# Routing steps spread over the slots of three turns, and the gate and up weights of an expert block in two transfers

### What is the reference?

```python
def _L0_ffn_ref(x, gate_w, gate_b, up_w, up_b, gp_w, gp_b, down_w, down_b):
    ...
    scores = jax.nn.softmax(xf @ gate_w.T + gate_b, axis=-1)
    top_w, top_idx = lax.top_k(scores, K)
    if NORM_TOPK:
        top_w = top_w / (top_w.sum(-1, keepdims=True) + 1e-20)
    comb = jnp.zeros((N, E), xf.dtype).at[jnp.arange(N)[:, None], top_idx].add(top_w)

    def step(acc, p):
        uw, ub, gw, gb, dw, db, w = p
        h = jax.nn.silu((xf @ gw.T + gb) * (xf @ uw.T + ub))
        return (acc + w[:, None] * (h @ dw.T + db), None)
    ...
xn = _layernorm(x, axis=-1)
x = x + _L0_attn_ref(xn, ...) + _L0_ffn_ref(xn, ...)
```

### What was edited?

In VectorE's program the routing steps leave the end of the first and the second turn and stand in the slots of the first, second and third turn; the third turn gets code of its own. The pieces are those of before, with the picks ahead of the differences of the logits. The list of blocks is made in a buffer that lies elsewhere. As the slots of the rows are known in the third turn, GpSimd scatters one tile first and then seven in each turn. In the experts, the gate and up weights of a block are loaded as two transfers with a semaphore each: the front (four of the seven chunks) when the front parts of the block two before are made, the rest when all its parts are. Between the two SyncE issues the down weights of the block two before and the rows of the block before.

```diff
@@ -84,12 +84,12 @@
...
-SEGMENTS = dict(lead=LEAD, first=FIRST, second=TURN, mid=TURN, last=LAST, tail=TAIL)
+SEGMENTS = dict(lead=LEAD, first=FIRST, second=TURN, third=TURN, mid=TURN, last=LAST, tail=TAIL)
 assert all(len(uses) % 2 == 0 for uses in SEGMENTS.values())
...
 Turn = namedtuple("Turn", "seg g f")
-LEADING, OPENING, SECOND, CLOSING, TRAILING = Turn("lead", 0, 0), Turn("first", 0, 0), Turn("second", 1, 0), Turn("last", NG - 1, NG - 2), Turn("tail", NG, NG - 1)
+LEADING, OPENING, SECOND, THIRD, CLOSING, TRAILING = Turn("lead", 0, 0), Turn("first", 0, 0), Turn("second", 1, 0), Turn("third", 2, 1), Turn("last", NG - 1, NG - 2), Turn("tail", NG, NG - 1)
...
-ROUTE_EXP, ROUTE_PICKS = 15, 16
+ROUTE_PICKS, ROUTE_EXP = 14, 16
 ROUTE_SLOTS = 24
-SCATTER_FIRST, SCATTER = 4, 6
+SCATTER_FIRST, SCATTER = 1, 7
...
-        rb = by_tile(sm[:, 1].rearrange("p h c -> p (h c)")[:, 0:NB * E])
+        rb = by_tile(h1[:, :, :].rearrange("p k c -> p (k c)")[:, 0:NB * E])
...
+        gu_rest_loaded = sems("gu_rest_loaded_0 gu_rest_loaded_1")
...
-            with eng.Fori(0, NG - 3) as f:
-                turn(Turn("mid", f + 2, f + 1))
+            turn(THIRD)
+            with eng.Fori(0, NG - 4) as f:
+                turn(Turn("mid", f + 3, f + 2))
             turn(CLOSING)
...
-            def load_record(dst, records, b, loaded):
+            def record_of(b):
 
                 e = sp.value_load(blk_e[0:1, ds(b, 1)], min_val=0, max_val=E - 1)
                 new = sp.value_load(blk_e[0:1, ds(b + NB, 1)], min_val=0, max_val=1)
-                sp.dma_start(dst, records[ds(e, 1)].rearrange("o p w -> p (o w)"), cond=new).then_inc(loaded, 16)
-
-            def load_gu(b, p, wait=True):
+                return e, new
+
+            gu_front, gu_rest = slice(0, (FCH - GA) * GUC), slice((FCH - GA) * GUC, GUW)
+
+            def load_gu_front(b, p, wait=True):
+                e, new = record_of(b)
+                if wait:
+                    sp.wait_ge(gu_split, (b - 2) * FCH + (FCH - GA))
+                    settle(sp)
+                sp.dma_start(raw_gu[:, p, gu_front], gu_rec[ds(e, 1), :, gu_front].rearrange("o p w -> p (o w)"), cond=new).then_inc(gu_loaded[p], 16)
+
+            def load_gu_rest(b, p, wait=True):
+                e, new = record_of(b)
                 if wait:
                     sp.wait_ge(gu_split, (b - 1) * FCH)
-                settle(sp)
-                load_record(raw_gu[:, p], gu_rec, b, gu_loaded[p])
+                    settle(sp)
+                sp.dma_start(raw_gu[:, p, gu_rest], gu_rec[ds(e, 1), :, gu_rest].rearrange("o p w -> p (o w)"), cond=new).then_inc(gu_rest_loaded[p], 16)
 
             def load_rows_of(b, p, wait=True):
...
             def load_dw(b, p, wait=True):
+                e, new = record_of(b)
                 if wait:
                     sp.wait_ge(dw_split, (b - 1) * DV)
                     settle(sp)
                     sp.wait_ge(dw_split_pool, (b - 1) * (FCH - DV))
                 settle(sp)
-                e = sp.value_load(blk_e[0:1, ds(b, 1)], min_val=0, max_val=E - 1)
-                new = sp.value_load(blk_e[0:1, ds(b + NB, 1)], min_val=0, max_val=1)
                 whole, tail = slice(0, DWW - D), slice(DWW - D, DWW)
                 for at, of, cs in ((slice(0, P), slice(0, P), whole), (slice(0, WIN), slice(0, WIN), tail), (slice(WIN, P), slice(0, WIN), tail)):
                     sp.dma_start(raw_dw[at, p, cs], dw_rec[ds(e, 1), of, cs].rearrange("o p w -> p (o w)"), cond=new).then_inc(dw_loaded[p], 16)
 
...
                 if wait:
                     sp.wait_ge(z_ready, (b - 1) * FCH)
                 settle(sp)
-                load_record(bias[:, p], bi_rec, b, bi_loaded[p])
+                sp.dma_start(bias[:, p], bi_rec[ds(e, 1)].rearrange("o p w -> p (o w)"), cond=new).then_inc(bi_loaded[p], 16)
             def turn(at):
                 b, n = m_use("Y3", at)
...
             for b in range(2):
-                load_gu(b, b, False)
+                load_gu_front(b, b, False)
+                load_gu_rest(b, b, False)
             turn(CLOSING)
...
             load_bias(0, 0, False)
             load_bias(1, 1, False)
             load_dw(1, 1, False)
-            load_gu(2, 0)
+            load_gu_front(2, 0)
+            load_gu_rest(2, 0)
             wait_dense_done(sp)
             store_last()
             load_rows_of(2, 0)
+            load_gu_front(3, 1)
+            load_gu_rest(3, 1)
             load_bias(2, 0)
+
             def load_block(b, p):
-                load_gu(b, p)
-                load_dw(b - 1, 1 - p)
-                load_rows_of(b, p)
-                load_bias(b, p)
+                load_gu_front(b, p)
+                load_dw(b - 2, p)
+                load_rows_of(b - 1, 1 - p)
+                load_gu_rest(b, p)
+                load_bias(b - 1, 1 - p)
             with sp.Fori(0, (NF - 4) // 2) as i:
-                load_block(i * 2 + 3, 1)
                 load_block(i * 2 + 4, 0)
-            for b in range(NF - 1, NB):
+                load_block(i * 2 + 5, 1)
+            for b in range(NF, NB):
                 load_block(b, b % 2)
+            load_dw(NB - 2, NB % 2)
+            load_rows_of(NB - 1, (NB - 1) % 2)
+            load_bias(NB - 1, (NB - 1) % 2)
             load_dw(NB - 1, (NB - 1) % 2)
...
@@ -702,8 +723,8 @@
             serve(0)
             rank_rows()
             serve(1)
+            pool.wait_ge(xs_filled, 16 * FILLS)
             slots_of_rows()
-            pool.wait_ge(xs_filled, 16 * FILLS)
             pool.wait_ge(weights_ready, 1)
             scatter(0, SCATTER_FIRST)
             with pool.Fori(0, NG - 4) as i:
...
                 if c == FCH - GA:
-                    act.wait_ge(gu_loaded[p], through(b, p, 16))
+                    act.wait_ge(gu_rest_loaded[p], through(b, p, 16))
                     if not isinstance(b, int) or b >= 2:
                         act.wait_ge(gu_full, (b - 1) * FCH)
...
-            def route_first():
-                pick_top(logits, r1[0], spare_mask)
-                pick_index(spare_mask, r1[1])
-                pick_select(one1, r1[1])
-                link(nc.vector.scalar_tensor_tensor(masked_logits[:, :, :], one1[:, :, :], -3e38, logits[:, :, :], ALU.mult, ALU.add))
-                pick_top(masked_logits, r1[2], spare_mask)
-
-            def route_second(c):
-                if c == 0:
+            def route_first(j):
+                if j == 0:
+                    pick_top(logits, r1[0], spare_mask)
+                    pick_index(spare_mask, r1[1])
+                elif j == 1:
+                    pick_select(one1, r1[1])
+                    link(nc.vector.scalar_tensor_tensor(masked_logits[:, :, :], one1[:, :, :], -3e38, logits[:, :, :], ALU.mult, ALU.add))
+                elif j == 2:
+                    pick_top(masked_logits, r1[2], spare_mask)
+                elif j == 3:
                     pick_index(spare_mask, r1[3])
-                elif c == 1:
+                else:
                     pick_select(one2, r1[3])
-                elif c == 2:
-                    dve.wait_ge(xw_split, 3)
-                    link(nc.vector.tensor_tensor(less_top[:, :, :], logits[:, :, :], spread(r1[0][:, :], big), ALU.subtract))
-                elif c == 3:
-                    link(nc.vector.tensor_tensor(r1[5][:, :], r1[2][:, :], r1[0][:, :], ALU.subtract))
-                    assert steps[0] == ROUTE_EXP
-                elif c == 4:
-                    link(nc.vector.tensor_tensor(picks[:, :, :], one1[:, :, :], one2[:, :, :], ALU.add))
-                    assert steps[0] == ROUTE_PICKS
+
+            def route_picks():
+                dve.wait_ge(xw_split, 3)
+                link(nc.vector.tensor_tensor(picks[:, :, :], one1[:, :, :], one2[:, :, :], ALU.add))
+                assert steps[0] == ROUTE_PICKS
+                link(nc.vector.tensor_tensor(less_top[:, :, :], logits[:, :, :], spread(r1[0][:, :], big), ALU.subtract))
+                link(nc.vector.tensor_tensor(r1[5][:, :], r1[2][:, :], r1[0][:, :], ALU.subtract))
+                assert steps[0] == ROUTE_EXP
 
...
-            def summed(src, dsts):
-                for n, dst in enumerate(dsts):
-                    ahead = 1 << n
-                    link(nc.vector.tensor_tensor(dst[:, ahead:E], src[:, ahead:E], src[:, 0:E - ahead], ALU.add))
-                    link(nc.vector.tensor_copy(dst[:, 0:ahead], src[:, 0:ahead]))
-                    src = dst
+            def summed_step(src, dst, ahead):
+                link(nc.vector.tensor_tensor(dst[:, ahead:E], src[:, ahead:E], src[:, 0:E - ahead], ALU.add))
+                link(nc.vector.tensor_copy(dst[:, 0:ahead], src[:, 0:ahead]))
 
...
             def route_pairs():
-                summed(pairs, r8[1:4])
+                for src, dst, ahead in ((pairs, r8[1], 1), (r8[1], r8[2], 2), (r8[2], ends, 4)):
+                    summed_step(src, dst, ahead)
```

(86 more changed lines are left out.)

### What did one profiled run look like?

How to read it: one execution, slowest core, us unless ns; L and a number is a source line. 1 busy time by engine, 2 the same in 40 slices (tenths; PEclk the granted TensorE clock), 3 DMA queues, 4 the chain that set the end, 5 groups by cost and what they waited for, 6 DMA issues and landing times.

```text
span 1081.2 us, 28579 instructions
## 1 busy us (share of the span) xinstructions
PE 1021.6 (94%) x8622; PEld 944.6 (87%) x8622; DVE 844.6 (78%) x1962; ACT 816.4 (76%) x1983; POOL 735.0 (68%) x1038
## 2 busy tenths in 40 slices
PE   4897988999999999989999999999999999999996
PEld 3675767888888888879999999999999999999996
DVE  6568787767676767667889988988898899987773
ACT  7766756687878787867888888888888788886674
POOL 4705237275757575623688998888898888887774
PEclk9999998999999999999999999999999999999688
DMA  9980010021212111415421222246324532366641
GB/s 305 324 262 1 26 64 18 25 79 44 73 49 73 49 49 49 179 42 160 152 68 30 33 35 39 39 124 200 73 30 101 136 73 35 96 204 205 209 147 42
DMA packets 62395, 106.49 MB, mean 98 GB/s; under 512 B 8961, under 2 KB 51457, under 8 KB 60161
## 3 DMA queue, kind: packets, MB, share of 16 engines
q1 hardware_dynamic: 48496, 86.83, 24.9%
q0 software_dynamic: 13840, 18.96, 9.4%
HBM read 128.55 MB, written 35.59 MB: 152 GB/s over the span
## 4 chain that ended last, share of the span: by engine, by line
PE 42%; POOL 24%; issue 15%; DVE 8%; DMA 5%; ACT 5%; POOLq 1%; SPq 0%; DVEq 0%; ACTq 0%
POOL ht L751 14%; PE bank L1556 9%; PE bank L1558 8%; PE bank L1557 8%; POOL dw_s L741 5%; PE bank L1657 4%; DMA out_dram<-ys,dest 4%; POOL out_dram L763 3%; PE bank L1683 3%; PE bank L1647 3%; PE bank L1692 2%; DVE h_l L1285 1%; ACT pt L857 1%; PE bank L1703 1%; ACT sm L852 1%
## 5 line engine op out<-in xcount | busy, mean ns | idle before, releaser
L1556 PE MATMUL bank<-xt_h,gu_s 128*128 128x256 f32 (+3 forms) x1014 | 291.2, 287 | 1.9 <-DVE hf L1438 1.5
L1557 PE MATMUL bank<-xt_l,gu_s 128*128 128x256 f32 (+3 forms) x1014 | 289.2, 285 | 0.0
L1558 PE MATMUL bank<-xt_h,gu_s 128*128 128x256 f32 (+3 forms) x1014 | 288.5, 285 | 0.0
L751 POOL TENSOR_TENSOR ht<-hf,ht 128x256 fp32r<-128x256 f32 (+3 forms) x266 | 230.5, 878 | 39.4 <-ACT ht L981 29.0
L1407 DVE TENSOR_TENSOR gu_s<-raw_gu,gu_s 128x512 fp32r<-128x512 f32 (+1 forms) x273 | 198.1, 747 | 2.1 <-ACT gu_s L988 1.8
L1556 PEld LDWEIGHTS bank<-xt_h,gu_s 128*128 128x128 f32 (+1 forms) x1014 | 195.8, 193 | 2.4 <-DVE gu_s L1407 1.6
L1558 PEld LDWEIGHTS bank<-xt_h,gu_s 128*128 128x128 f32 (+1 forms) x1014 | 195.9, 193 | 0.0
L1557 PEld LDWEIGHTS bank<-xt_l,gu_s 128*128 128x128 f32 (+1 forms) x1014 | 195.4, 193 | 0.0
L969 ACT ACTIVATE gs<-bank,bias 128x256 f32<-128x256 f32 (+1 forms) x234 | 105.4, 452 | 81.7 <-PE bank L1558 75.9
L763 POOL DMA_INDIRECT out_dram<-ys,dest x71 | 120.3, 1694 | 54.1 <-POOL ht L751 30.7
L852 ACT ACTIVATE sm<-sm,least 128x256 f32<-128x256 f32 x256 | 127.0, 501 | 26.5 <-DVE least L1227 26.4
(11 more groups left out here) (222 smaller groups left out, 2617.0 us busy)
## 6 DMA issues: line engine op xcount, KB each, us to landing
raw_gu<-in_gu_dram SPq DMA_DIRECT2D x39, 1648.0 KB
raw_dw<-in_dw_dram SPq DMA_DIRECT2D x39, 768.0 KB
xr<-xs_dram SPq DMA_DIRECT2D x32, 258.0 KB
xs_dram<-zrec SPq DMA_DIRECT2D x5, 1548.0 KB, 15.3
raw_dw<-in_dw_dram SPq DMA_DIRECT2D x78, 64.0 KB
xwin<-xt_dram SPq DMA_DIRECT2D x7, 640.0 KB, 4.4
xt_dram<-xt SPq DMA_DIRECT2D x8, 512.0 KB, 5.3
xres<-in_x_dram SPq DMA_DIRECT2D x8, 512.0 KB, 3.5
```

The source lines that it names most:

```text
L751: nc.gpsimd.tensor_tensor(low, hf[0:m, ring(c), 0:n], ht[0:m, p, 0, c, 0:n].bitcast(F32), ALU.subtract).then_inc(h_split, 1)
L1556: nc.tensor.matmul(dst, lhs[0], rhs[0], start=start, stop=False)
L1557: nc.tensor.matmul(dst, lhs[0], rhs[1], start=False, stop=False)
L1558: return nc.tensor.matmul(dst, lhs[1], rhs[0], start=False, stop=stop)
```

### How long did it take before?

| | before |
|---|---|
| median of 3 runs (lowest to highest) | 1083.82 us (1083.06 to 1084.24) |
| time of the profiled execution | 1083.94 us |
| its span | 1081.2 us |
| TensorE busy | 1021.6 us (94%) |
| VectorE busy | 844.6 us (78%) |
| ScalarE busy | 816.4 us (76%) |
| GpSimd busy | 735.0 us (68%) |
| GpSimd's 64 scatters of rows (L679) | 63.8 us busy, 52.5 us idle before them |
| loads of gate and up weights (raw_gu) | 39 issues of 1648.0 KB |

### What was expected?

Bounds: TensorE behind VectorE's small steps in the dense turns; weight loads and the clock after stalls in the last seven expert blocks. 1083.8 − 12 − 8 = 1064, said as 1066 us, 1053 to 1079 in 8 cases of 10.

### Faster or slower?

The edit saved 2.5% of the run time.

The changed kernel takes 1056.68 us (median of 4 runs, 1055.29 to 1057.38) where the kernel before takes 1083.44 us beside it: a ratio of 0.9754, 95% interval 0.9737 to 0.9771.

A forecast was written before the change was run, and what follows sets the result against it.

The forecast's parts named there:

- 12 for routing: Ends of turns one and two: moving routing steps into slots gains about 12 us of the 20.8 they cost.
- 8 for the weights: Last seven expert blocks: asking earlier for the first four weight chunks gains 8 us of 13.1 lost.
- the 2 us that it took off the gain at the end: Whole kernel: forecast raised from 1064 to 1066 us, as slots rarely absorb all.
- The estimate that slots absorb most of routing's cost: First three turns: of 20.8 us, 4 return in the first and 5 in turns two and three; about 12 gained.
- 20.8 us: Ends of turns one and two: cost of routing against undisturbed turns of 54.5 us, a slow clock after it included.
- 13.1 us: Last seven expert blocks: VectorE's weight waits of 1.85 and 2.55 us plus clock losses of 5.0 and 3.7 us.
- a wait on GpSimd: Between the first weight load and the slow stretch: may hold the clock down alone, so 8 of 13.1 us taken.
- The way to the other side: Slots and expert blocks: the 20 us return, GpSimd is crowded, rows stall TensorE; about 1088 us, slower 0.09.
- the cost of routing returns in the slots: Slots of the dense turns: if VectorE is the bound there, the 20 us return.
- expert rows queued behind weights stall TensorE: Expert blocks: rows now queued behind weights stall TensorE; part of the case for about 1088 us.
- GpSimd is crowded by the later slot numbers: Dense turns: later slot numbers crowd GpSimd, though its seventh tile, about 5 us a turn, should fit 8.3 idle.

### Why was the prediction right in direction, and where its sizes failed?

The prediction said 1066 us, 1053 to 1079, faster with a chance of 0.86; measured were 1056.7. Direction and range held. The gain in its sum was too small in all of its three terms: 14.4 us were won up to the end of the last turn, where it had 12 for routing; 11.4 in the expert blocks, where it had 8 for the weights; and the 2 us that it took off the gain at the end answered to nothing.

**The main cause, routing: its steps left the one place in a turn where TensorE waits on VectorE.** At the end of a turn TensorE's GELU layer waits for ScalarE's h, which waits for VectorE's h_l, which queued behind routing; the second product in the next turn waits for the last h_l itself. TensorE's waits from 84 to 180 us, the kernel before and then the changed one (in us: total, times, longest; the first two of each list):

```profile
PE bank L1556 <- ACT h L875: 7.4, 2, 3.7
PE bank L1556 <- DVE h_l L1285: 3.8, 1, 3.8
```

```profile
PE bank L1732 <- DVE x L1290: 2.6, 1, 2.6
PE bank L1585 <- DVE k L1226: 0.7, 1, 0.7
```

The 11.2 us are gone, and what is left is not routing. From x2t_l, at the end of a turn, to the first pt copy of the next, VectorE took 19.9 and 23.7 us; the changed kernel takes 15.2 and 14.0:

```profile
105.75 0.68 DVE L1257 COPY pt<-bank 128x512 f32<-128x512 f32 x1
...
162.04 0.68 DVE L1257 COPY pt<-bank 128x512 f32<-128x512 f32 x1
```

The changed kernel's last turn ends 14.4 us earlier, and with the routing part alone, the loads as before, the kernel took 1067.3 us against 1086.1 beside it, with the last turn ending 13.7 us earlier in its profile. The estimate that slots absorb most of routing's cost was right in kind and too careful in size: of 20.8 us it gave back 4 in the first turn and 5 in the next two. Measured were 3.2 us in the first turn, though two profiles with nothing changed up to there already differ by 1.8 (87.4 and 89.2), and 57.5 + 54.6 − 2 × 54.5 = 3.1 us in the next two, where 54.5 us is a turn without routing.

**What the steps cost at either place.** VectorE's small steps are not small beside GpSimd. An addition of 4 columns took 2.54 us at the end of the second turn, beside a GpSimd subtraction that began just before it and ended with it; in the changed kernel's slots, where GpSimd has finished and waits for the slots of the rows, it takes 0.16. VectorE and GpSimd of the kernel before, then VectorE of the changed one:

```profile
154.83 2.54 DVE L1131 TENSOR_TENSOR zrec<-zrec 128x4 f32<-128x4 f32 x1
```

```profile
154.65 2.69 POOL L585 TENSOR_TENSOR xw_l<-xwin,xw_h 128x1152 fp32r<-128x1152 f32 x1
```

```profile
179.00 0.16 DVE L1150 TENSOR_TENSOR zrec<-zrec 128x4 f32<-128x4 f32 x1
```

The Trainium skill, page "SBUF — State Buffer", section "Who interferes with whom", says that the port pair which VectorE and GpSimd share is an exclusive lock, and that a VectorE instruction with two inputs in SBUF contends with a GpSimd instruction that reads SBUF. The trace agrees: the addition ends at 157.37 us and GpSimd's subtraction at 157.34. Yet keeping GpSimd away from these steps gains nothing by itself: in the kernel before with GpSimd held until the uninterrupted routing steps at the turn's end were done, the stretch of these steps shrank by 3.6 and 4.9 us and the time stayed at 1085.0 us against 1085.5. GpSimd's work then met the h_l steps behind them (2.56 us for 0.69), and TensorE's waits for h and h_l were 11.2 us as before. As this moved the contention and didn't remove it, how much of the 14.4 us is the place alone and how much the contention at that place stays open.

**The weights: right that asking earlier helps, wrong in what the late request costs.** The step that failed is the price of 8 us. It was a part of 13.1 us: VectorE's two waits for the gate and up weights (raw_gu) in the 128-row blocks, 4.4 us, and the slow clock in two windows of 10 us behind them, 8.7; a wait on GpSimd was named as a doubt. VectorE's waits were not TensorE's: TensorE was idle for 3.0 us in these blocks before and for 3.4 after. The slow clock was more, about 14.0 us over the whole stage. And the 256-row blocks, which gave 3.0 us, had no term.

Nor are VectorE's waits the main thing by the runs. With the new routing, splitting the transfer without asking earlier took the waits for raw_gu away and gave 2.1 us (1067.3 to 1065.2 us), not told from noise; asking for the front while the block two before is still being split gave 9.7 (1067.3 to 1057.6 us), even with VectorE waiting for both parts. What falls with the earlier request and not with the split is GpSimd's wait for its scatters of result rows to land: 12.7 us in the kernel before, 15.7 with the transfer split but asked for late, 2.6 in the changed one.

In the 256-row blocks this wait is nearly all of the gain, by a run of its own: with the late, split loads and two chunks more for the scatters to land, the kernel took 1059.8 us for 1065.2 (about 2 us of this lie ahead of the last turn's end, where nothing was edited). GpSimd's wait fell from 5.6 us to nothing in these blocks, and the stage from 448.7 to 445.4 us; 444.8 is what the early request takes in the three profiles that have it. What TensorE itself waited for there is GpSimd's part of the down weights (dw_s): its weight loads waited 2.6 us for it, and 0.3 with the later copy (1.7 in the kernel before, none with the change). VectorE's waits for GpSimd's ht don't tell it, as they stayed at 17 us while the stage became shorter. Why the waits end sooner beside an early request is only argued: the 624 KB that are now asked for at a block's end, when the scatters go out, were 1648. In the traces the median time from a scatter's issue to its landing is much the same (3.9 us before, 3.8 after); the longest is 7.8 and 6.7.

In the 128-row blocks, 8.4 us, the gain is clock: TensorE's idle time hardly changed, but its granted clock rose from 0.86 to 0.95. The two slow stretches of the kernel before have different stalls ahead of them. Before the longer one TensorE waited 0.93 and 0.48 us for GpSimd's dw_s, with the second wait ending at 998.0 us; before the shorter one 1.48 us for VectorE, up to 1045.6 us, just after VectorE's wait of 2.55 us for raw_gu. The windows of the two blocks (columns: stretch and its length in us, busy us of TensorE's matmuls, its weight loads, VectorE, ScalarE and GpSimd, granted clock, DMA share, GB/s):

```profile
997.70:1014.60 16.90, 16.64 (x85) 16.65 (x86) 10.92 (x21) 9.39 (x27) 12.24 (x23) 0.55 0.62 191
...
1039.10:1054.00 14.90, 13.42 (x92) 13.31 (x92) 10.26 (x21) 9.36 (x27) 10.65 (x18) 0.77 0.32 94
```

A level of 0.50 is 1.2 of 2.4 GHz. Not every such stall has a slow stretch behind it: in the changed kernel one of 1.37 us has, and one of 1.02 us has none. The stage also differs between profiles of the same loads: 99.7, 100.3 and 95.5 us in three kernels with the loads of before, against 91.3, 91.7 and 91.0 in the three with the early request; 8.4 us is one pair of these. How much of it belongs to the weights and how much to the scatters stays open: the split, late loads, without a wait for raw_gu, took 93.8 us, and with more time for the scatters, 8.1 us of GpSimd's wait left and two waits for raw_gu back (3.1 us), 93.7. That 8 us had been forecast for just these blocks is thus partly luck.

**The way to the other side was partly real.** The prediction had named three dangers: that the cost of routing returns in the slots, that expert rows queued behind weights stall TensorE, and that GpSimd is crowded by the later slot numbers. Of routing's cost about 6 us came back, as told above. TensorE did wait for rows, 2.4 us in two waits with the change, and the clock averaged 0.73 from 990 to 1000 us behind one of them; it was outweighed. That the new order of the loads is the cause is not shown: with the routing part alone and the loads of before, TensorE waited 1.5 us in two for rows. GpSimd was not overcrowded: the tile more left it 2.1 to 3.5 us of idle time a turn where it had 8.3.

### What carries over to other kernels?

Work that no one waits for soon belongs where its engine idles, not behind the last step of a stage whose next step is already awaited; read the cost of its place as the stage's length against an undisturbed one, as the slow clock is then counted too. A load that no engine waits for can still cost: look at what else moves by DMA at that moment, such as a scatter whose landing another engine needs. In a stage of short blocks, price a stall by the granted clock of the stretch behind it rather than by its own length, and look at the stage in several profiles, as the same loads gave 95.5 to 100.3 us here.

### What did the runs show of the hardware that was not expected?

A VectorE addition of 4 columns that takes 0.16 us alone took 2.54 us, to the end of a GpSimd instruction beside it; keeping the two apart in one place (3.7 us for 7.3) moved the delay to the next (h_l 2.56 us for 0.69), and the time stayed the same. And in the 128-row blocks the difference of 8.4 us is granted clock, 0.86 to 0.95, at an idle time of TensorE of 3.0 and 3.4 us: stalls of 1.4 and 1.5 us stood ahead of stretches at or near 0.50 that were ten us long or more, while another of 1.0 us had none.
